# One-core adaLN block with attention and experts: start-up loads, key writes and statistics are given other engines and places

### Which function is being tuned?

```python
mod = (_silu(L0_c) @ L0_wmod).reshape(L0_c.shape[0], 6, 1, -1)
sa, ca, ga, sb, cb, gb = (mod[:, 0], mod[:, 1], mod[:, 2], mod[:, 3], mod[:, 4], mod[:, 5])
...
h = _layernorm(x, axis=-1) * (1 + ca) + sa
x = x + ga * _L0_attn_ref(h, L0_attn_Wq, L0_attn_bq, L0_attn_Wk, L0_attn_bk, L0_attn_Wv, L0_attn_bv, L0_attn_Wo, L0_attn_bo)
h = _layernorm(x, axis=-1) * (1 + cb) + sb
x = x + gb * _L0_ffn_ref(h, L0_ffn_router_w, L0_ffn_router_b, L0_ffn_w1, L0_ffn_b1, L0_ffn_w2, L0_ffn_b2, L0_ffn_ln_g, L0_ffn_ln_b)
```

```python
q = apply_rope(q)
k = apply_rope(k)
att = jnp.einsum('bhqd,bhkd->bhqk', q, k) / scale
...
att = jax.nn.softmax(att, axis=-1)
y = jnp.einsum('bhqk,bhkd->bhqd', att, v)
```

### What does the change do?

ScalarE issues the loads of `wq4`, `bq4` and the rotary tables at the start, beside SyncE's queue, and the first projection waits for `wq4` alone. The zero fill of `V` on ScalarE moves ahead to before its first part. ScalarE issues all six key writes of batch 0 (it had three), and two of the eight fills of batch 0, behind `mod_rows(0)`. VectorE's statistics of batches 2 to 7 move: none is left inside `split_k`; 2 to 5 stand behind the four `rope_part` of batch 1, and 6 and 7 behind the maxima of heads 8 and 9. The copy `scb` stands behind `split_k(0)`. TensorE runs `mod_rows(0)` behind the projections of batch 1, `mod_rows(2)` at head 5, and turns the first maxima ahead of head 8.

```diff
--- before.py
+++ after.py
@@ -232,7 +232,7 @@
         acc_scr = nc.dram_tensor("acc_scr", [AROWS, D], F32).ap()
 
 
-        names = """x0_in x1_in x_in first_in ones_set w_in wo_in cleared rows_cleared V_zero silu_steps modT_ps mod_steps scb_sb modR_ps modR_sb ln_in gb_steps twice scratch_zero
+        names = """x0_in x1_in x_in first_in ones_set w_in wq_in wo_in cleared rows_cleared V_zero silu_steps modT_ps mod_steps scb_sb modR_ps modR_sb ln_in gb_steps twice scratch_zero
             statA rstdA xnA rsA_steps hT_ps hT_sb proj_ps rope_sb ropesum r1_sb part1 part2 parts_sb
             parts_out fill0 fill1 v_ps v_sb job_ps job_free msplit mT_ps mrow_sb mrow_out m_in0 m_in1
             score_ps score_free masked pv_ps Y_sb den_out den_in rden_sb rden_out rb_in yn_sb
@@ -258,8 +258,7 @@
             sp.dma_start(wmod, d["wmod"]).then_inc(s["first_in"], 16)
             sp.dma_start(cst[:, TABLES:], d["cst"][:, TABLES:]).then_inc(s["first_in"], 16)
             sp.dma_start(Xt[:, 2], x_rows[:, 1]).then_inc(s["x1_in"], 16)
-            sp.dma_start(cst[:, 0:TABLES], d["cst"][:, 0:TABLES]).then_inc(s["w_in"], 16)
-            for tile, name in ((wq4[:, :, :], "wq4"), (bq4[:, :], "bq4"), (wv[:, :], "wvT"), (identb[:, :], "identb"),
+            for tile, name in ((wv[:, :], "wvT"), (identb[:, :], "identb"),
                                (causal[:, :], "causal"), (sameb[:, :], "sameb"), (boc[:, :], "bo"), (wr[:, :], "wr")):
                 sp.dma_start(tile, d[name]).then_inc(s["w_in"], 16)
             for tile, name in ((bvb[:, :], "bv"), (brb[:, :], "br")):
@@ -270,24 +269,24 @@
                 sp.wait_ge(s[name], value)
                 sp.nop(nofuse=True)
 
-            def write_parts(b, par, t, halves=(0, 1)):
+            def write_parts(b, par, t):
 
                 wait("parts_sb", 2 * b + t + 1)
-                for hh in halves:
+                for hh in range(2):
                     rows = slice(64 * hh, 64 * hh + 64)
                     for part, first, n in ((0, 0, 3), (1, 3, 2), (2, 5, 1)):
                         src = parts[rows, 0, part:part + 1, :].to_broadcast([64, n, T]) if t == 0 else parts[rows, 1, 0:n, :]
                         sp.dma_start(qk_scr[par, t, hh, first:first + n].rearrange("s r t -> r s t"), src)\
                             .then_inc(s["parts_out"], 16)
 
-            def fill(b, par, hf, after):
+            def fill(b, par, hf, after, halves=(0, 1)):
 
                 wait("parts_out", 192 * (b + 1))
                 if after is not None:
                     wait("score_ps", after)
                 if not isinstance(b, int) or b > 0:
                     wait(f"fill{hf}", 64 * b)
-                for hh in range(2):
+                for hh in halves:
                     js = slice(4 * hf, 4 * hf + 4)
                     src = [qk_scr[par, t, hh].rearrange("s (f j) t -> (s f) j t", j=PAIRS)[:, js] for t in range(2)]
                     sp.dma_start(Qt[hh:TROWS:2, par, hh, js, :], src[0]).then_inc(s[f"fill{hf}"], 16)
@@ -363,9 +362,8 @@
                                  zrow[:, :].unsqueeze(1).to_broadcast([P, (end - first) // P, ROW])).then_inc(s["scratch_zero"], 16)
 
             write_parts(0, 0, 0)
-            write_parts(0, 0, 1, halves=(0,))
             sp.wait_ge(s["rows_cleared"], 1)
-            fill(0, 0, 0, None)
+            fill(0, 0, 0, None, halves=(0,))
             fill(0, 0, 1, None)
             for k in range(2):
                 write_parts(1, 1, k)
@@ -593,20 +591,21 @@
                     mm = pe.matmul(S[:, k, 0:3 * D], scb[:, b, :], wmod[:, 3 * D:6 * D], start=True, stop=True)
                 mm.then_inc(s["modR_ps"], 1)
 
-            pe.wait_ge(s["w_in"], 16 * NW)
+            pe.wait_ge(s["wq_in"], 16)
             for n in range(4):
                 project(0, 0, n)
             turn_x(1)
-            mod_rows(0)
             for n in range(4):
                 project(1, 1, n)
+            mod_rows(0)
             mod_rows(1)
+            pe.wait_ge(s["w_in"], 16 * NW)
             for h in range(H - LAG):
+                if h == 8:
+                    turn_max(0, 0)
                 max_scores(0, 0, h, slice(None))
-                if h == 8:
+                if h == 5:
                     mod_rows(2)
-                if h == 9:
-                    turn_max(0, 0)
             pe.wait_ge(s["modR_sb"], 9)
             for k in range(2):
                 pe.wait_ge(*held[k])
@@ -807,21 +806,30 @@
                 act.wait_ge(s["top_diff"], n + 1)
                 act.activation(rm[:, 4, lo:hi], rm[:, 3, lo:hi], ACT.Exp).then_inc(s["e2_sb"], 1)
 
+            act.dma_start(wq4[:, :, :], d["wq4"]).then_inc(s["wq_in"], 16)
+            act.dma_start(bq4[:, :], d["bq4"]).then_inc(s["w_in"], 16)
+            act.dma_start(cst[:, 0:TABLES], d["cst"][:, 0:TABLES]).then_inc(s["w_in"], 16)
             act.wait_ge(s["first_in"], 48)
             act.activation(sct2[:, :], sct[:, :], ACT.Exp, scale=-1.0).then_inc(s["silu_steps"], 1)
             act.wait_ge(s["mod_steps"], 2)
             turn_x(0, 0)
+            act.activation(V[:, :, :, :].rearrange("p a n c -> p (a n c)"), cst[:, TABLES:TABLES + 1].to_broadcast([P, 4 * QT * H * 16]),
+                           ACT.Copy, scale=0.0).then_inc(s["V_zero"], 1)
             part1(0, 0)
             part2(0, 0)
             part1(0, 1)
             turn_x(1, 1)
             part2(0, 1)
             act.wait_ge(s["parts_sb"], 2)
-            for part, first, n in ((0, 3, 2), (0, 0, 3), (0, 5, 1)):
-                act.dma_start(qk_scr[0, 1, 1, first:first + n].rearrange("s r t -> r s t"), parts[64:P, 1, 0:n, :]).then_inc(s["parts_out"], 16)
-            act.activation(V[:, :, :, :].rearrange("p a n c -> p (a n c)"), cst[:, TABLES:TABLES + 1].to_broadcast([P, 4 * QT * H * 16]),
-                           ACT.Copy, scale=0.0).then_inc(s["V_zero"], 1)
+            for hh in range(2):
+                for first, n in ((0, 3), (3, 2), (5, 1)):
+                    act.dma_start(qk_scr[0, 1, hh, first:first + n].rearrange("s r t -> r s t"), parts[64 * hh:64 * hh + 64, 1, 0:n, :])\
+                       .then_inc(s["parts_out"], 16)
             mod_rows(0)
+            act.wait_ge(s["parts_out"], 192)
+            act.wait_ge(s["rows_cleared"], 1)
+            act.dma_start(Qt[1:TROWS:2, 0, 1, 0:4, :], qk_scr[0, 0, 1].rearrange("s (f j) t -> (s f) j t", j=PAIRS)[:, 0:4]).then_inc(s["fill0"], 16)
+            act.dma_start(Kt[1:TROWS:2, 0, 0:4, :], qk_scr[0, 1, 1].rearrange("s (f j) t -> (s f) j t", j=PAIRS)[:, 0:4]).then_inc(s["fill0"], 16)
             for step in (part1, part2):
                 for k in range(2):
                     step(1, k)
@@ -1181,18 +1189,15 @@
                 dve.scalar_tensor_tensor(rope[:, n, :], source, bq4[:, n:n + 1], cf["cos" if n % 2 == 0 else "sin"],
                                          ALU.add, ALU.mult).then_inc(s["rope_sb"], 1)
 
-            def split_k(b, batches):
+            def split_k(b):
 
                 k, rest = rope[:, 2, :], rope[:, 3, :]
                 dve.wait_ge(s["rope_sb"], 4 * b + 4)
                 dve.wait_ge(s["ropesum"], 2 * b + 1)
                 dve.tensor_tensor(k, k, rest, ALU.add).then_inc(s["ropesum"], 1)
-                for other in batches[:-1]:
-                    stats_first(other)
                 dve.wait_ge(s["part1"], 2 * b + 2)
                 dve.wait_ge(s["r1_sb"], 2 * b + 1)
                 dve.tensor_tensor(rest, k, parts[:, 1, 0, :], ALU.subtract).then_inc(s["r1_sb"], 1)
-                stats_first(batches[-1])
                 dve.wait_ge(s["part2"], 2 * b + 2)
                 dve.wait_ge(s["parts_sb"], 2 * b + 1)
                 dve.tensor_tensor(parts[:, 1, 2, :], rest, parts[:, 1, 1, :], ALU.subtract).then_inc(s["parts_sb"], 1)
@@ -1308,24 +1313,23 @@
             c.step(dve.tensor_scalar(gabo[:, 1:], modT[:, 2, 1:], boc[:, 0:1], None, ALU.mult))
             rope_part(0, 2)
             rope_part(0, 3)
+            split_k(0)
             dve.tensor_copy(scb, sct2[:, :].unsqueeze(2).to_broadcast([P, NB, P])).then_inc(s["scb_sb"], 1)
             dve.wait_ge(s["x_in"], 16 * (NB - 2))
-            split_k(0, [2, 3])
-            rope_part(1, 0)
-            stats_first(4)
-            rope_part(1, 1)
-            rope_part(1, 2)
-            stats_first(5)
-            rope_part(1, 3)
+            for n in range(4):
+                rope_part(1, n)
+                stats_first(2 + n)
             dve.wait_ge(s["V_zero"], 1)
             clear(V[:, :, :, HD:HD + 1], 1.0)
             dve.sem_inc(s["job_free"], MAX_BANKS)
             for h in range(H - LAG):
                 maxima(0, h)
                 if h == 2:
-                    split_k(1, [6, 7])
+                    split_k(1)
                 if h == 7:
                     split_max(0, 0)
+                if h in (8, 9):
+                    stats_first(h - 2)
             dve.wait_ge(s["cleared"], NCLEAR)
```

(2 more changed lines are left out.)

### What did one profiled run look like?

How to read it: one execution, slowest core, us unless ns; L and a number is a source line. 1 busy time by engine, 2 the same in 40 slices (tenths; PEclk the granted TensorE clock), 3 DMA queues, 4 the chain that set the end, 5 groups by cost and what they waited for, 6 DMA issues and landing times.

```text
span 683.1 us, 12936 instructions
## 1 busy us (share of the span) xinstructions
PE 504.3 (74%) x3759; PEld 302.7 (44%) x3759; DVE 455.2 (67%) x1243; ACT 283.1 (41%) x509; POOL 389.1 (57%) x518
## 2 busy tenths in 40 slices
PE   4569998989989979989989898200145998888400
PEld 2225555546545555545555444100013776566300
DVE  4789878777787878687766703687774555541187
ACT  1513666645666646666646663100001322223122
POOL 4854474763854745748635563394015777777554
PEclk9969999998999999999989989755556999999855
DMA  7554125143153252251440083400001222322544
GB/s 220 118 130 134 25 51 158 21 97 117 21 135 88 48 122 60 58 150 20 96 131 1 23 247 94 122 1 6 0 9 41 76 79 83 94 78 71 161 123 123
DMA packets 68261, 58.62 MB, mean 86 GB/s; under 512 B 13584, under 2 KB 61584, under 8 KB 67920
## 3 DMA queue, kind: packets, MB, share of 16 engines
q1 hardware_dynamic: 64704, 51.02, 29.5%
q0 software_dynamic: 3072, 6.49, 3.3%
q10 hardware_dynamic: 432, 0.39, 0.3%
HBM read 31.89 MB, written 25.99 MB: 85 GB/s over the span
## 4 chain that ended last, share of the span: by engine, by line
PE 52%; DVE 17%; issue 11%; DMA 6%; POOL 6%; SPq 4%; ACT 2%; DVEq 1%; POOLq 0%; ACTq 0%
PE S L527 11%; PE S L502 9%; PE S L481 9%; PE S L536 4%; PE S L726 4%; PE S L483 3%; PE S L456 3%; DVE nmx L1216 3%; DVE rope L1406 2%; PE S L717 2%; POOL PT L1085 2%; SPq L280 2%; POOL acc_scr L1093 2%; PE S L574 1%; ACT PT L781 1%
## 5 line engine op out<-in xcount | busy, mean ns | idle before, releaser
L1216 DVE TENSOR_REDUCE nmx<-S 128x1 f32<-128x512 f32 (+3 forms) x352 | 205.9, 633 | 77.0 <-PE S L483 74.5
L781 ACT ACTIVATE PT<-S 128x512 f32<-128x512 f32 x320 | 169.1, 598 | 59.3 <-PE S L502 59.2
L949 POOL TENSOR_SCALAR_AFFINE_SELECT PT<-PT 128x256 f32<-128x256 f32 x256 | 95.0, 407 | 112.2 <-ACT PT L781 112.0
L481 PE MATMUL S<-Kt,Qt 96*128 96x512 bf16 (+3 forms) x512 | 129.3, 313 | 12.2 <-DVE nmx L1216 9.6
L502 PE MATMUL S<-Qt,Kt 98*128 98x512 bf16 (+3 forms) x512 | 95.8, 308 | 13.6 <-issue 7.4
L483 PE MATMUL S<-causal,identb 128*128 128x128 bf16 x512 | 99.9, 226 | 0.0
L1085 POOL DMA_INDIRECT PT<-h_scr,Qt x48 | 50.6, 1053 | 58.5 <-issue 50.7
L527 PE MATMUL S<-PT,V 128*32 128x512 f32 (+3 forms) x1056 | 81.2, 450 | 2.1 <-POOL PT L949 2.1
L481 PEld LDWEIGHTS S<-Kt,Qt 96*128 96x128 bf16 x512 | 51.3, 100 | 57.5 <-DVE nmx L1216 24.9
L502 PEld LDWEIGHTS S<-Qt,Kt 98*128 98x128 bf16 x512 | 43.4, 100 | 50.9 <-ACT PT L781 16.6
L1093 POOL DMA_INDIRECT acc_scr<-PT,Qt x48 | 48.9, 1019 | 19.4 <-issue 13.4
(11 more groups left out here) (192 smaller groups left out, 718.2 us busy)
## 6 DMA issues: line engine op xcount, KB each, us to landing
Qt<-qk_scr SPq DMA_DIRECT2D x32, 192.0 KB, 3.3
Kt<-qk_scr SPq DMA_DIRECT2D x32, 192.0 KB, 3.6
qk_scr<-parts SPq DMA_DIRECT2D x31, 192.0 KB, 2.8
acc_scr<-zrow SPq DMA_DIRECT2D x2, 2048.0 KB, 12.5
V<-in_w SPq DMA_DIRECT2D x16, 256.0 KB, 3.2
qk_scr<-parts SPq DMA_DIRECT2D x31, 128.0 KB, 2.8
h_scr<-h SPq DMA_DIRECT2D x9, 256.0 KB, 3.6
X<-in_x SPq DMA_DIRECT2D x8, 256.0 KB, 4.3
```

What stands on the lines that cost most here:

```text
L481: pe.matmul(bank[:, e * w:e * w + w], Qt[0:TROWS, par, g % 2, g // 2, P * qt:P * qt + P], Kt[0:TROWS, par, g // 2, 0:w], start=True, stop= ...
L781: act.activation(o, bank if k < 2 else bank.rearrange("p (h n) -> p h n", h=2), ACT.Exp, scale=SCALE)\
L949: pool.affine_select(out=blocks, in_=blocks, compare_op=ALU.is_ge, fill=0.0, base=0, pattern=[[0, 2], [1, P]], channel_multiplier=-1).then ...
L1216: dve.tensor_reduce(nmx[:, hf, qt, o + 1 - heads:o + 1], S[:, EXP_BANKS + n % MAX_BANKS, 0:heads * w].rearrange("p (e n) -> p e n", e=head ...
```

### What were the times without the change?

| | us |
|---|---|
| time, median of 3 (681.05 to 685.44) | 681.88 |
| time of the profiled execution | 684.88 |
| span of the profiled execution | 683.1 |
| TensorE busy in the span | 504.3 (74%) |
| VectorE busy | 455.2 (67%) |
| ScalarE busy | 283.1 (41%) |
| GpSimd busy | 389.1 (57%) |
| first score block of batch 0 (start) | 36.37 |
| first scores of the loop (start) | 60.95 |

### What did the forecast say?

The prediction took the change to be worth at most what it moves the loop's first scores (60.95 us), as TensorE paces the rest. Late fills +1.2 and statistics and turn -1.0 gave +0.2 us: 682.0 us, range 679.0 to 685.0.

### Did it help?

The kernel now needs 1.5% more time.

The changed kernel took 692.53 us (median of 4, 689.38 to 693.82) against 681.46 us before (4 runs): ratio 1.0147, 95% interval 1.0106 to 1.0188. It is slower by 1.5%. The profiled execution took 693.34 us.

What follows compares the result with a forecast made beforehand.

Steps and rivals of the forecast that it cites:

- only the prologue counts: Whole kernel: the change touches only the prologue, some 61 of 683 us; from there TensorE sets the pace, busy 62.70 of 65.
- TensorE makes those behind the last projection of batch 1, which ended at 29.4 and will end a little later: Prologue: the modulation rows ahead of ScalarE's two fills wait for that projection; the fills arrive at about 37.5 us.
- ScalarE's two late fills: Wait before the maxima: ScalarE issues its two fills behind its modulation rows; they arrive at about 37.5 us, 1.2 us later.
- the prediction's other way: Strongest way to the other side: ScalarE's fills not held up, landing 1.5 us early, with the queue's 1.0 us: 679.4 us.
- 2.5 us of statistics leave the path to the first maxima: Behind the fills: statistics leave VectorE's path and the turn comes earlier; only 1.0 us of this gain counts.
- SyncE's queue would cap the gain: Maxima's write, issued at 56.84 us: SyncE's queue was busy with weights until 55.86, so only 1.0 us of gain counts.
- The first wait: Prologue's wait for weights until 11.70 us: shrinks to modulated input at 11.03, up to 0.7 us gained, expected eaten by competing loads.
- Key parts are ready about 1.4 us earlier: Prologue, batch 0's key split: without statistics inside it, the key parts are ready about 1.4 us earlier.
- The parts' landing: Prologue's wait for part writes until 31.09 us: with two queues issuing the writes, they land 0.8 us earlier.

### Why was the prediction wrong?

It said 682.0 us (679.0 to 685.0), no change; the measured 692.53 us are 1.5% slower than the 681.46 us before.

- **That only the prologue counts, and that the loop keeps what it does: right.** Over eight kernels (before, changed, and six variants of the changed one), what follows the loop's first scores took 618.1 to 622.2 us, whether they came at 60.95 or at 70.18.
- **"TensorE makes those behind the last projection of batch 1, which ended at 29.4 and will end a little later": this step failed, and it cost most.** That projection ended at 36.28 us, 6.9 us later. The projections wait for VectorE's rotations, and the change put the copy of the condition directly in front of these. The prediction didn't price the copy in its new place; before, its row showed 1.3 us. It took 4.15 us there, beside GpSimd's memsets, and 0.68 us when these were held back. The first rotation of batch 1 so started 4.9 us later (29.54 instead of 24.62). The other 2.0 us are TensorE's: it had idled 5.5 us ahead of these projections instead of 2.0, its granted clock was 0.50 instead of 1.00, and the middle two took 3.78 us instead of 1.98. Holding the memsets alone gave only 1.05 us at the first score block and no measurable time, so the slow copy is one link and not the whole cause.
- **That ScalarE's two late fills would set the start of the maxima, 1.2 us late: too small by 4.4 us, and only one of two links.** The last of these fills landed at about 41.8 us, but TensorE itself was not free before 41.75, and the first score block came at 41.94. With the two fills given back to SyncE the kernel took 693.03 us, as the changed one. Both links hang on TensorE's order. Six modulation matmuls (`mod_rows`) stand behind the projections, ScalarE's copies of their result behind them, and six more matmuls behind the copies, ahead of the first score block: 36.11 to 41.75 us. The prediction counted the first six for ScalarE's fills and left out that TensorE itself has to go through all twelve. Before, the first six ran at 20.38 us in idle time, and the second six ended at 36.16, 0.21 us ahead of the first score block; the prediction's other way, fills that land 1.5 us early, would have found the TensorE of that kernel busy. With the copy and these six put back in their old places the first block came 3.86 us earlier and the kernel took 688.26 us, with everything else changed.
- **"2.5 us of statistics leave the path to the first maxima", worth 1.0 us: wrong in sign.** That was the gain it gave to the statistics and the earlier turn. The two statistics had stood where VectorE waits for ScalarE and GpSimd in its split of batch 1's key. Without them it idled there for 0.7 + 1.2 us and did them later besides. With TensorE's modulation matmuls moved from head 8 to head 5 and the turn ahead of head 8, which opened holes of 1.3 and 0.9 us in VectorE's queue, the stage from the first score block to the loop's first scores became 3.66 us longer. With these three put back as before and nothing else, it took 24.41 instead of 28.24 us, and the kernel 687.58 us. That SyncE's queue would cap the gain did not come to matter: the write of the maxima's rows was issued at 61.62 us, and the scores waited until 70.18 for TensorE to make the last score blocks, at a granted clock of 0.50 where it had been 1.00 before.
- **The first wait, "a gain of up to 0.7 us" that competing transfers would eat: right in kind, mis-sized.** They ate it and 1.5 us more: the first projection started at 13.22 instead of 11.75 us. With the three loads given back to SyncE's queue it started at 11.58, but the kernel still took 689.94 us, with an interval that overlaps that of the changed kernel.
- **"Key parts are ready about 1.4 us earlier": mis-sized.** They were ready at 25.55 instead of 24.52 us; taken from the first projection's start, that is 0.4 us earlier. With the copy and the statistics gone from between them, operations of VectorE and GpSimd now met: GpSimd's first subtraction took 1.67 instead of 1.15 us beside VectorE's addition, and VectorE's first subtraction 1.29 instead of 0.66 us beside GpSimd's second. The parts' landing, forecast 0.8 us earlier, came later: the first fill went out at 32.59 instead of 31.14 us.

**The main cause** is thus the order of work in the queues of VectorE and TensorE, at two places: small work that had filled waiting time (a copy with six matmuls at 19 to 22 us, two statistics at 41 to 45 us, and six matmuls at head 8, for which TensorE then had a lead) was moved to where the next stage waits for it. With these two places alone put back as before, and all new issues of ScalarE kept, the time was 682.25 us, ratio to before 0.9999 (0.9965 to 1.0032). That the two places are the cause is shown by this; the shares of the single pieces within each, and of TensorE's lower clock, are read from the traces and were not tried one by one.

### What carries over to other kernels?

Before a filler is moved off a path, look at the idle time in front of its neighbours: a row that reads "0.0 idle" because another one stands in the wait gives back nothing when that one goes, and the moved work is paid again elsewhere. When a small piece is moved behind another stage, follow every queue that it passes through (here VectorE, TensorE, ScalarE, TensorE) and not the one edge that the change is about. Where one repair uncovers the next wait, undoing single parts shows little; undo the whole order of a stage at once.

### What did the runs show of the hardware?

- **VectorE's copy beside a row of GpSimd's memsets.** The same 128x1024 f32 copy took 0.68 us with GpSimd idle, 1.30 to 1.64 us beside one of its operations, which had started first, and 4.15 or 4.16 us in the four kernels where it met the row of memsets. The chain of waits doesn't name it: it shows 0.09 us of the copy and then 3.90 us of "issue". The Trainium skill ("SBUF — State Buffer", section "Who interferes with whom") says that a copy in VectorE's two-port mode and a GpSimd operation lock each other out of a shared pair of ports, the first to start keeping it for its whole instruction, and that a VectorE operation with two inputs in SBUF contends with a GpSimd operation that reads SBUF. The traces agree with both. For the second, the order of the starts decided who paid: in the changed kernel VectorE's addition started 0.04 us ahead of GpSimd's subtraction, and the two took 0.69 and 1.67 us; with the memsets held the subtraction started 0.01 us ahead, and they took 1.68 and 1.15 us. The traces add that a row of memsets back to back keeps the copy out through several of them: it ended at 29.62 us, having got on with it only after the memset that ended at 28.92, going by its 0.68 us alone.
- **A second issuing engine delays the first loads.** With 770 KB issued by ScalarE beside SyncE's, X was there at 4.78 to 5.07 us and the constants at 7.84 to 9.96 us, in six traces; with all loads in SyncE's queue at 3.54 and 3.94, and at 6.52 and 6.84 us, in two. The Trainium skill ("DMA: Bandwidth & Descriptors", section "Issuing engines are not separate DMA queues") says that transfers of all issuers interleave on the same 16 DMA engines and that a second issuer saves only the time of the issue; these landings agree. In the two kernels with the modulation matmuls back in their early place, ScalarE's two fills went out beside SyncE's at about 31.6 us, and SyncE's landed 4.4 to 5.0 us after the issue (medians of the `Qt` and the `Kt` fills) instead of 3.3 to 3.4; the one that the first score block waited for took 5.7 and 5.5 us instead of 3.3.
- **The clock took back a lead.** In both the changed kernel and the one with the loads given back to SyncE, TensorE idled some 5.5 us ahead of batch 1's middle projections, and its granted clock was 0.50 (1.2 GHz) in the 2 us stretches from 26 us on. The last projection and the six modulation matmuls came 2.2 us earlier with the loads given back, but ran at 0.50 instead of 1.00 (2.4 GHz), took 2.07 and 3.29 us instead of 1.13 and 2.10, and ended where they had ended in the changed kernel, at 38.2 us. A gain ahead of a stretch where TensorE has idled and its clock has fallen can be lost in that stretch.
